# The MoE gate computed from the raw rows with centred weights, with the norm's factor applied to the logits

## The edit

The gate's matmul takes the raw rows instead of the normed ones, so the turns no longer wait for the norm. The weights are centred once by a small matmul with the matrix (identity minus 1/64), which takes the row's mean out; the norm's factor and the bias are applied to the logits on VectorE. The statistics of the last norm run by halves instead of four groups. ScalarE writes the normed rows with an Identity activation whose scale is the factor and whose bias is minus mean times factor; before, VectorE did. The expert is chosen by comparing the scaled logits with their largest instead of the shares, and the reciprocal of the sum of the exponents is itself the largest probability, so a share is no longer computed for every expert. The scatters of a half now wait for the index, the probability and the normed rows separately. The loads of the experts' weights are waited for later, and a memset of the ones row is gone. The diff, with little of its context:

```diff
@@ -141,7 +141,7 @@
-        expo = sb("expo", [128, 8])
+        expo = sb("expo", [128, HB + 1])
@@ -202,7 +202,8 @@
-        gwa = sb("gwa", [L, NE])
+        gwa, gwc, cmat = sb("gwa", [D, NE]), sb("gwc", [D, NE]), sb("cmat", [D, D])
+        gbb, nmr = sb("gbb", [128, NE]), sb("nmr", [128, NS])
@@ -225,7 +226,8 @@
-        mk_ok, one_ok = sem("mk_ok"), sem("one_ok")
+        mk_ok = sem("mk_ok")
+        gw_in, gc_done, gc_cp, nm_ok, n4_ok = (sem(n) for n in ("gw_in", "gc_done", "gc_cp", "nm_ok", "n4_ok"))
@@ -273,13 +275,13 @@
-        def normed(kind):
-
-            return up[:, :, 0:D] if kind == 3 else uu[:, :, :]
-
-        def stream(kind):
-
-            return up[:, :, D:2 * D] if kind == 3 else hh[:, :, :]
+        def half(s):
+
+            return slice((HB + 1) * s, HB + 1 + HB * s)
+
+        def half_places(s):
+
+            return slice(3 * NS + half(s).start, 3 * NS + half(s).stop)
@@ -333,7 +335,8 @@
-            sp.dma_start(gwa[:, :], t["gw"]).then_inc(moe_in, 16)
+            sp.dma_start(gwa[:, :], t["gw"]).then_inc(gw_in, 16)
+            sp.dma_start(gbb[:, :], t["gb"]).then_inc(gw_in, 16)
@@ -486,24 +489,23 @@
-                if g == 2:
-                    po.wait_ge(l1_done, 2 * UNITS)
-                    po.wait_ge(ln_pow, 2 * G + 2)
-                    po.memset(utb[D:L, :], 1.0).then_inc(one_ok, 1)
-                    po.wait_ge(one_ok, 1)
                 root(2, g)
 
             po.wait_ge(tc_cp, 2)
             po.wait_ge(ln_u, 3 * G)
             h = hh[:, 1:NS, :]
             po.tensor_tensor(h, h, tconv[:, :].unsqueeze(1).broadcast_to([128, PAIRS, D]), ALU.add).then_inc(tc_add, 1)
-            for g in range(G):
-                root(3, g)
+            for s in range(2):
+                po.wait_ge(ln_vs, 3 * G + s + 1)
+                v = half_places(s)
+                po.tensor_tensor(lrs[:, v, 0], lvs[:, v, 0], expo[:, 0:HB + 1 - s], ALU.pow).then_inc(ln_pow, 1)
 
             po.wait_ge(z_out, 16 * NE * SC // ZR)
             po.wait_ge(id_ok, 3)
             for c in range(PAIRS):
                 if c % HB == 0:
+                    po.wait_ge(prob_ok, c // HB + 1)
+                    po.wait_ge(n4_ok, c // HB + 1)
@@ -670,11 +672,23 @@
+            def normed_last(s):
+
+                sc.wait_ge(nm_ok, s + 1)
+                for j in range(half(s).start, half(s).stop):
+                    m = sc.activation(up[:, j, 0:D], up[:, j, D:2 * D], ACT.Identity, bias=nmr[:, j:j + 1],
+                                      scale=lrs[:, 3 * NS + j, :])
+                m.then_inc(n4_ok, 1)
+
+            sc.wait_ge(gc_done, 1)
+            sc.copy(gwc[:, :], bank(6, NE, D, 256)).then_inc(gc_cp, 1)
             turned_last(0)
             turned_last(1)
+            normed_last(0)
+            turned_last(2)
             gate_exp(0)
-            turned_last(2)
             turned_last(3)
+            normed_last(1)
@@ -702,7 +716,7 @@
-                    m = ve.bn_stats(bst[:, kind, j, :], stream(kind)[:, j, :])
+                    m = ve.bn_stats(bst[:, kind, j, :], hh[:, j, :])
@@ -730,7 +744,7 @@
-                        m = ve.tensor_scalar(normed(kind)[:, j, :], stream(kind)[:, j, :], lmean[:, o, :], lrs[:, o, :],
+                        m = ve.tensor_scalar(uu[:, j, :], hh[:, j, :], lmean[:, o, :], lrs[:, o, :],
@@ -750,6 +764,7 @@
+            ve.tensor_scalar(cmat[:, :], ident[0:D, 0:D], 1.0 / D, None, ALU.subtract).then_inc(mk_ok, 1)
@@ -1013,11 +1028,32 @@
-            for g in range(G):
-                mean(3, g)
-                var(3, g)
-                if g:
-                    scale(3, g - 1)
+            def last_stats(s):
+                for j in range(half(s).start, half(s).stop):
+                    m = ve.bn_stats(bst[:, 3, j, :], up[:, j, D:2 * D])
+                chain(m)
+
+            def last_var(s):
+
+                v, h = half_places(s), half(s)
+                chain(ve.tensor_tensor(lsum[:, v, :], bst[:, 3, h, 1:3], bst[:, 3, h, 4:6], ALU.add))
+                ve.tensor_scalar(lmean[:, v, 0], lsum[:, v, 0], -0.5, None, ALU.mult)
+                chain(ve.tensor_tensor(ldif[:, v, 0], bst[:, 3, h, 1], bst[:, 3, h, 4], ALU.subtract))
+                chain(ve.scalar_tensor_tensor(lsqd[:, v, 0], ldif[:, v, 0], D / 4.0, ldif[:, v, 0], ALU.mult, ALU.mult))
+                chain(ve.tensor_tensor(lsqd[:, v, 0], lsqd[:, v, 0], lsum[:, v, 1], ALU.add))
+                ve.tensor_scalar(lvs[:, v, 0], lsqd[:, v, 0], 1.0 / D, LN_EPS, ALU.mult, ALU.add).then_inc(ln_vs, 1)
+
+            def shift(s):
+
+                v = half_places(s)
+                ve.wait_ge(ln_pow, 3 * G + s + 1)
+                ve.tensor_tensor(nmr[:, half(s)], lmean[:, v, 0], lrs[:, v, 0], ALU.mult).then_inc(nm_ok, 1)
+
+            last_stats(0)
+            last_var(0)
+            last_stats(1)
+            shift(0)
+            last_var(1)
@@ -1026,32 +1062,23 @@
-            best, total, share, rank, base, place, row, dropped = (rb[:, i, :] for i in range(8))
+            best, total, rank, base, place, row, dropped = (rb[:, i, :] for i in range(7))
 
             def choice(s):
 
-                n = HB + 1 - s
-                v = slice((HB + 1) * s, (HB + 1) * s + n)
+                n, v = HB + 1 - s, half(s)
                 e_, p_ = (ra[i][:, 72 * s:72 * s + NE * n] for i in range(2))
                 hot = ra[2][:, 72 * s:72 * s + NE * HB]
-                prob = up[:, v, 2 * D]
 
                 def over(x):
                     return x.unsqueeze(2).broadcast_to([128, n, NE])
 
-                logit = bank(6 + s, NE * n)
                 ve.wait_ge(gt_done, s + 1)
-                chain(ve.tensor_reduce(best[:, v], be(logit), X, ALU.max))
-                ve.tensor_tensor(be(e_), be(logit), over(best[:, v]), ALU.subtract).then_inc(gt_sub, 1)
-                if s == 0:
-                    scale(3, G - 1)
-                ve.wait_ge(gt_exp, s + 1)
-                chain(ve.tensor_reduce(total[:, v], be(e_), X, ALU.add))
-                chain(ve.reciprocal(share[:, v], total[:, v]))
-                chain(ve.tensor_tensor(be(p_), be(e_), over(share[:, v]), ALU.mult))
-                ve.tensor_reduce(prob, be(p_), X, ALU.max).then_inc(prob_ok, 1)
-                ve.wait_ge(prob_ok, s + 1)
-                chain(ve.tensor_tensor(be(p_), be(p_), over(prob), ALU.is_equal))
+                chain(ve.tensor_tensor(be(p_), be(bank(6 + s, NE * n)), over(lrs[:, half_places(s), 0]), ALU.mult))
+                chain(ve.tensor_tensor(be(p_), be(p_), gbb[:, :].unsqueeze(1).broadcast_to([128, n, NE]), ALU.add))
+                chain(ve.tensor_reduce(best[:, v], be(p_), X, ALU.max))
+                ve.tensor_tensor(be(e_), be(p_), over(best[:, v]), ALU.subtract).then_inc(gt_sub, 1)
+                chain(ve.tensor_tensor(be(p_), be(p_), over(best[:, v]), ALU.is_equal))
@@ -1064,8 +1091,15 @@
-
                 chain(ve.tensor_scalar(base[:, v], rank[:, v], -float(SL), float(NE * SL - 1), ALU.mult, ALU.add))
+
+            def share(s):
+
+                n, v = HB + 1 - s, half(s)
+                e_ = ra[0][:, 72 * s:72 * s + NE * n]
+                ve.wait_ge(gt_exp, s + 1)
+                chain(ve.tensor_reduce(total[:, v], be(e_), X, ALU.add))
+                ve.reciprocal(up[:, v, 2 * D], total[:, v]).then_inc(prob_ok, 1)
@@ -1098,7 +1132,12 @@
+                if s:
+                    share(1)
                 places(s)
+                if s == 0:
+                    share(0)
+                    shift(1)
@@ -1480,9 +1519,11 @@
+            pe.wait_ge(gw_in, 32)
+            pe.wait_ge(mk_ok, 3)
+            pe.wait_ge(y_add, G)
+            pe.matmul(bank(6, NE, D, 256), cmat[:, :], gwa[:, :], start=True, stop=True).then_inc(gc_done, 1)
             pe.wait_ge(cv_add, 4)
-            pe.wait_ge(y_add, G)
-            pe.wait_ge(moe_in, 16 * 4)
@@ -1490,19 +1531,18 @@
-                pe.wait_ge(ln_u, 3 * G + g + 1)
+                    pe.wait_ge(cls_add, 1)
                 for j in range(wide(g)):
                     at = 128 * j
                     b = 4 if g % 2 else at // 512
-                    m = pe.transpose(bank(b, 128, D, at % 512), up[:, slots_of(g).start + j, 0:D], ident)
+                    m = pe.transpose(bank(b, 128, D, at % 512), up[:, slots_of(g).start + j, D:2 * D], ident)
                 m.then_inc(ut_done, 1)
 
             def gate(g):
                 pe.wait_ge(ut_cp, 4 * G + g + 1)
-                pe.wait_ge(one_ok, 1)
                 for j in range(slots_of(g).start, slots_of(g).stop):
                     at = NE * (j - (HB + 1) * (g // 2))
-                    m = pe.matmul(bank(6 + g // 2, NE, 128, at), utg[0:L, j, :], gwa[:, :], start=True, stop=True)
+                    m = pe.matmul(bank(6 + g // 2, NE, 128, at), utg[0:D, j, :], gwc[:, :], start=True, stop=True)
@@ -1516,12 +1556,17 @@
+            turn_last(0)
+            turn_last(1)
+            pe.wait_ge(gc_cp, 1)
+            gate(0)
+            gate(1)
```

(13 more changed lines are left out.)

## What the kernel has to compute

```python
h = h + _L1_attn_ref(_layernorm(h), ...)        # a long convolution along the rows, u is the normed h
h = h + _L1_ffn_ref(_layernorm(h), ...)

def _L1_ffn_ref(h, gate_w, gate_b, w1, b1, w2, b2):
    T = B * L                                    # 32 * 65 rows
    C = ceil(1.25 * T / E)                       # E = 8 experts
    x = h.reshape(T, D)                          # D = 64
    logits = x @ gate_w + gate_b
    probs = softmax(logits)
    idx = argmax(probs)
    prb = probs[idx]
    one_hot = one_hot(idx, E)
    pos = (cumsum(one_hot, axis=0) * one_hot).sum(-1) - 1
    kept = pos < C
    buf[idx, pos] = x                            # rows over the capacity are dropped
    hmid = relu(einsum('ecd,edf->ecf', buf, w1) + b1)
    ybuf = einsum('ecf,efd->ecd', hmid, w2) + b2
    y = ybuf[idx, pos] * (prb * kept)
    return nan_to_num(y)
```

## The kernel as it stood

| | us |
|---|---|
| median of 3 runs | 280.97 |
| lowest and highest | 277.08, 281.86 |
| the profiled execution, own time | 276.52 |
| its span | 274.7 |
| PE busy | 194.1 (71%) |
| DVE busy | 165.8 (60%) |
| ACT busy | 87.6 (32%) |
| POOL busy | 115.2 (42%) |

### Its profile

How to read it: one execution, slowest core, us unless ns; L and a number is a source line. 1 busy time by engine, 2 the same in 40 slices (tenths; PEclk the granted TensorE clock), 3 DMA queues, 4 the chain that set the end, 5 groups by cost and what they waited for, 6 DMA issues and landing times.

```text
span 274.7 us, 4709 instructions
## 1 busy us (share of the span) xinstructions
PE 194.1 (71%) x1774; PEld 123.7 (45%) x1774; DVE 165.8 (60%) x512; ACT 87.6 (32%) x154; POOL 115.2 (42%) x143
## 2 busy tenths in 40 slices
PE   5997688887798694988998399937830099956800
PEld 4854233543446352545433168925620067735700
DVE  4479537999999979235957754167670004943850
ACT  2332656266564344793376000001200004211000
POOL 5214024373667349621801414023057720573573
PEclk9999999999999979799599757755555559995555
DMA  7996000000000200000067950030001135000000
GB/s 254 415 388 239 0 2 0 2 0 4 0 4 4 85 0 2 0 2 0 0 132 171 201 150 0 5 71 7 0 31 58 38 84 132 4 15 9 12 20 13
DMA packets 11947, 17.55 MB, mean 64 GB/s; under 512 B 7701, under 2 KB 10426, under 8 KB 11220
## 3 DMA queue, kind: packets, MB, share of 16 engines
q1 hardware_dynamic: 10261, 15.51, 18.9%
q0 software_dynamic: 1376, 1.48, 1.9%
q10 hardware_dynamic: 288, 0.27, 0.3%
HBM read 12.86 MB, written 4.75 MB: 64 GB/s over the span
## 4 chain that ended last, share of the span: by engine, by line
PE 46%; DVE 17%; issue 12%; POOL 12%; ACT 7%; DMA 3%; POOLq 1%; another core or an unknown queue 1%; SPq 0%; DVEq 0%; ACTq 0%
PE ps L1135 7%; POOL expert_slots L508 4%; PE ps L1148 4%; PE ps L1480 4%; PE ps L1301 3%; PE ps L1548 3%; PE ps L1558 3%; POOL out L521 3%; PE ps L1327 3%; PE ps L1314 2%; PE ps L1505 2%; POOL rx L388 2%; DVE rs L783 2%; PE ps L1339 2%; DVE rxt L859 2%
## 5 line engine op out<-in xcount | busy, mean ns | idle before, releaser
L1135 PE MATMUL ps<-c_sb 128*128 128x256 f32 x76 | 24.1, 483 | 18.8 <-DMA expert_slots<-rx,ixs 15.4
L381 POOL TENSOR_TENSOR lrs<-lvs,expo 128x4 f32<-128x4 f32 (+1 forms) x16 | 18.2, 1140 | 43.2 <-DVE lvs L716 43.2
L521 POOL DMA_INDIRECT out<-rv x24 | 23.1, 964 | 25.4 <-DVE rv L1117 19.3
L388 POOL TENSOR_TENSOR rx<-rxt,rc 128x512 f32<-128x512 f32 x16 | 17.2, 1080 | 36.3 <-DVE rc L866 36.3
L1135 PEld LDWEIGHTS ps<-c_sb 128*128 128x128 f32 x76 | 18.4, 249 | 22.3 <-issue 15.5
L508 POOL DMA_INDIRECT expert_slots<-rx,ixs x16 | 15.7, 982 | 14.5 <-DVE ixs L1087 10.0
L1124 DVE TENSOR_SCALAR rz<-ps 128x336 f32<-128x336 f32 x8 | 4.0, 503 | 26.4 <-PE ps L1548 22.9
L1548 PE MATMUL ps<-rz,rx 65*128 65x336 f32 x32 | 14.2, 548 | 6.9 <-ACT rz L688 4.3
L1274 PE MATMUL ps<-c_sb,rx 128*128 128x128 f32 x64 | 11.2, 301 | 8.7 <-POOL rx L388 8.7
L683 ACT COPY rz<-ps 64x336 f32<-64x336 f32 x8 | 3.4, 432 | 43.2 <-PE ps L1540 36.5
L958 DVE TENSOR_TENSOR rv<-rv,wb 128x512 f32<-128x512 f32 x16 | 13.1, 945 | 4.9 <-PE ps L1327 3.1
(11 more groups left out here) (252 smaller groups left out, 446.7 us busy)
## 6 DMA issues: line engine op xcount, KB each, us to landing
rx<-in_x SPq DMA_DIRECT2D x3, 1536.0 KB, 11.9
rxt<-kernel_windows SPq DMA_DIRECT2D x2, 1024.0 KB, 9.8
rxt<-in_x SPq DMA_DIRECT2D x1, 1536.0 KB, 19.0
expert_slots<-rxt SPq DMA_DIRECT2D x8, 170.6 KB, 17.1
kernel_windows<-kx SPq DMA_DIRECT2D x1, 1024.0 KB, 8.7
rv<-expert_slots SPq DMA_DIRECT2D x3, 341.2 KB, 5.2
rx<-in_w SPq DMA_DIRECT2D x1, 520.0 KB
rz<-in_qkvu SPq DMA_DIRECT2D x1, 518.0 KB, 8.7
```

What stands on the lines that cost most here:

```text
L381: po.tensor_tensor(lrs[:, v, 0], lvs[:, v, 0], expo[:, 0:wide(g)], ALU.pow).then_inc(ln_pow, 1)
L388: po.tensor_tensor(pp[p % 2].rearrange("p (h j) -> p h j", h=NH), sx[p % 3].rearrange("p (h j) -> p h j", h=NH), rc[:, p % 3].unsqueeze(2) ...
L521: po.indirect_dma_start(out=tokens_out, out_offset=bass.IndirectOffsetOnAxis(ap=row, axis=0), in_=xb[0:SP, k, D:2 * D], in_offset=None, bo ...
L1135: pe.matmul(bank(b, 256), ident, c128[:, 0:256], start=True, stop=True)
```

## Measured

Faster: a run takes 4.2% less time than it did.

| | before | after |
|---|---|---|
| median, us | 280.89 (10 runs) | 270.65 (10 runs) |
| lowest and highest, us | 277.08, 281.93 | 265.61, 272.25 |
| profiled execution, us | 276.52 | 266.04 |
| its span, us | 274.7 | 264.2 |

The ratio after to before is 0.9581, with a 95% interval of 0.9506 to 0.9656. Applied to the 280.97 us of before that is 269.2 us, 11.8 us less, where 274.1 was forecast and 269.5 was the low end of the range. Measured again on another chip, the same pair gave 0.9786 (0.974 to 0.9832).

What follows compares the result with a forecast made beforehand. One chain was taken to bound the kernel: convolution's last sum at 181.1 us, first half's index at 199.85, then 17 back-to-back GpSimd scatters. First scatter at 193.9 against 200.83 gains 6.9; 280.97 less 6.9 gives 274.1 us, range 269.5 to 278.5.

Steps and rivals of the forecast that it cites:

- a gain of 6.9 us: Gate, start of the first scatter: forecast at 193.9 us against 200.83, with the later stages moving by as much.
- the first half's logits 6 us earlier: Gate: without the wait for the norm and the alternating steps, first nine slots' logits ready at about 187.7 us, not 193.7.
- the way from logits to scan: Gate: loses exponent, sum, reciprocal, product and one maximum, gains scaling and bias; estimated 3.2 us against 4.56, scan at about 190.9.
- The scan to the index: Gate, between scan and first half's index: claimed to stay at 1.58 us, as before.
- 0.5 us for the probability that a scatter now waits for: Gate, after the index: sum and reciprocal of the share add about 0.5 us; index to scatter otherwise stays 0.98 us.
- the normed rows on ScalarE: Beside the gate: nine ScalarE activations, claimed ready near 188 us and to cost nothing.
- The second half's index: Gate: claimed to come while the first half's scatters still run, so it adds no time.
- The way to a slower kernel that the forecast named: Experts' stage: earlier scatters and stores meet a worse phase, TensorE's idle from 240 to 254 us outgrows the gain; 283 us.
- The extra matmul on TensorE: TensorE, the added matmul: claimed to cost some tenths of a us at most.
- only the way to the first scatter counts: From the convolution's last sum to the first scatter: only this way's shortening shifts the later stages, by the same amount.
- the convolution to end where it did before: Convolution ahead of the gate: its last sum taken to end at 181.1 us, as before.

## Looking back

### Why the prediction was right on the gate and missed 3 us ahead of it

**The main cause of the outcome is the gate's shorter way to the first scatter.** From the last sum of the convolution to the first of 17 indirect DMAs it took 19.70 us before and 12.30 after, 7.40 us less, with 12.29 to 12.31 in every profile that has the new gate and 19.70 in both that have the old. With the new gate and the memset of before put back where it stood, so that the gate's part of the change acts alone, the profiled span was 267.6 us against 274.7, and the ratio to before 0.9716 (0.9673 to 0.9759) on one chip and 0.9734 (0.9682 to 0.9786) on another, 273.0 and 273.5 us on the scale of the 280.97 that the forecast started from. It had said a gain of 6.9 us and 274.1.

**The steps of the forecast in the gate.** It put the first half's logits 6 us earlier in relation to the last sum; they came 6.37 earlier (6.21 against 12.58 us). It put the way from logits to scan at 3.2 us against 4.56 before; it took 3.10. The scan to the index stayed (1.42 us against 1.41). It added 0.5 us for the probability that a scatter now waits for; from the index to the scatter it took 1.57 against 1.15, 0.42 more. These are the 7.40 us: 6.37 and 1.46 gained, 0.01 and 0.42 lost. They are read from the traces; the parts of the new gate did not run one by one. It let the normed rows on ScalarE end near 188 us of the old trace, which is 6.9 us behind the last sum; nine activations took 3.09 us and ended 7.7 behind it, 4.6 us ahead of the first scatter, so they cost nothing, as said. The second half's index was ready while the first half's scatters ran (195 us against the ninth scatter at 200.5), and the scatters kept their pitch, so the stages behind moved by as much. The way to a slower kernel that the forecast named, experts that idle longer because they start earlier, did not come: from the last scatter to the last store it took 48.75 us against 48.55. The extra matmul on TensorE ended ahead of the convolution's last sum, and the turns began 0.06 us behind that sum, so it cost nothing where some tenths had been allowed.

**The failed step: "only the way to the first scatter counts".** The forecast took the convolution to end where it did before, at 181.1 us, and gave no term to the memset of a row of ones that the change removes, so that this part of the gain stood at nothing in its sum. In the two profiles it ends at 177.75 us instead of 181.13, which is 3.38 of the 10.5 us between the spans. The memset ran on GpSimd beside four scalings on VectorE, some 16 us ahead of the convolution, and they took 2.32 us instead of 0.98. With the memset put back into the kernel after, beside the scalings, they took 2.32 us again and the convolution started at 170.37 instead of 166.68, 16.38 us behind the scalings' start instead of 13.13. With the same memset moved behind the scalings in the kernel before, they took 0.98, and the way from the scalings to the convolution fell from 16.40 to 13.12 us. The memset took 1.90 us in either place. The Trainium skill, "SBUF — State Buffer", section "Who interferes with whom", says that VectorE and GpSimd share one pair of ports, that tensor_scalar can enter a mode that takes it, and that whoever comes second is blocked for the other's whole instruction. By that rule the scalings wait until the memset ends, and the trace agrees: it ends at 155.89 us and the last of the four at 156.22, and one of them is recorded with 2042 ns instead of some 310. Which mode the scalings ran in no run here shows.

**The delay costs more than its length.** The overlap makes the scalings 1.34 us longer and the convolution starts 3.3 us later. A delay of 1.34 us by six harmless scalings, with no memset, made the same way 2.89 us longer: TensorE idled for 4.69 us instead of 3.35, and eight matmuls behind took 1.97 instead of 1.10 us, as they ran at the lower of the clock's two levels, 1.2 GHz, and no longer at 2.4. Over the four matmuls that TensorE resumes with and these eight the granted clock was 1.00 in the kernel after (154.96 to 156.58 us) and 0.50 in the kernel before (156.66 to 159.59). Counted from the scalings' start, the kernel before is 1.35 us behind when TensorE resumes, 2.66 when VectorE takes up the sum of the eight matmuls, and 3.27 at the convolution. So the smaller half is the wait and the larger half the clock granted after it.

**What the times show, and what stays open.** From the scalings to the convolution it is 2.9 to 3.3 us longer with the overlap in all three pairs of profiles that differ by the memset alone, in its place or its presence. The medians do not show this. With the memset moved behind the scalings in the kernel before the ratio was 1.0035 (0.9986 to 1.0085), and on one chip the kernel after, the one with the memset beside the scalings and the one with it behind them had medians of 271.19, 270.06 and 269.63 us. But an execution that gets the lower clock in the experts' stage is some 4 us longer (52.6 us from the last scatter to the last store at a clock of 0.50, against 48.5 at a higher one), and of the executions of these kernels on two chips 20 of 24 without the overlap had a mean granted clock of 0.787 or less, and 10 of 34 with it; the others had 0.795 or more. Among executions of a like mean clock the kernel before gains 2.9 us by moving the memset (278.1 against 281.0, at the lower clock), and the kernel after loses 2.5 (at the lower) or 4.0 (at the higher) with the memset put back beside the scalings, though some of these groups hold one execution only. Whether the earlier start of the experts makes the lower clock more likely was not tried, and in the first measurement the kernel after had it in only 7 of 12 executions.

**How much of the miss is luck.** The ratio of the first measurement, 0.9581 (0.9506 to 0.9656), which gives 269.2 us and 11.8 us of gain, is larger than the traces' gain of 10.5 us, and on another chip the same pair gave 0.9786 (0.974 to 0.9832). The medians of the first measurement, 280.89 and 270.65, are 10.2 us apart, and among executions of a like mean clock on the other chip it was 9.9 (lower clock) and 11.3 (higher, one execution of after). So some 7.4 us are the gate's and some 3 the overlap's, and what goes beyond them in the 11.8 is most likely the mixture of clocks: eight of the ten executions of before took 279.2 to 281.9 us there, about what those at the lower clock took elsewhere, though their clock is not on record. So it is chance that the time came out below the 269.5 of the range, where the median of 270.65 lies inside it; that it came out some 3 us below the forecast is the missing term. A range that reached down to 269.5 left little room for a second effect beside this spread.

### What to carry to other kernels

List everything that a change removes, also what lies far from its stage, and look at which instruction of another engine overlaps it in the trace: an instruction off the critical path can stretch one that is on it. Where TensorE waits for such an instruction, price the wait by the clock behind it as well, from the same matmuls in rows at either level. Before medians of a few executions are compared, sort these by their mean granted clock, as an effect of 3 us can hide behind one of 4. And where a chain ends in DMAs issued one after the other at a fixed pitch, the gain is the shift of the first one, provided that the data for the later ones still come in time.

### What the runs showed of the hardware that was not expected

- A memset of one partition (1x2176, 1.90 us) on GpSimd stretched four 128x64 fp32 scalings on VectorE from 0.98 to 2.32 us; the number of partitions that it writes did not make it harmless. The memset itself took no longer beside them.
- TensorE's granted clock differs between executions of almost the same program at the same place: 0.58 or 0.87 from 95 to 108 us, and 0.50 or 0.76 from 225 to 245 us, though the kernels have the same operations there. The mean over an execution fell into two groups, 0.765 to 0.787 and 0.795 to 0.826.
- The power -0.5 on GpSimd took 1.80 us for nine columns and 1.01 for four, so one operation on a half is cheaper than two on groups, but its result comes later. It came at 182.1 us, ahead of the logits at 184.0.
- An Identity activation of 64 columns with scale and bias from SBUF took 428 ns, and nine in a row 3.09 us, a pitch of about 0.34. The same rows took VectorE 0.98 us for four.
